# A decoder layer on one core: later context loads, a new order of block loads, and mask additions moved in GpSimd's queue

## The chip, the cores and the metric

The kernel runs on one core of one Trainium2 chip. The metric is the device time of the launch in microseconds. The engines are named as in the profile: PE is TensorE's matmul side and PEld its weight loads, DVE is VectorE, ACT is ScalarE, POOL is GpSimd, SP is SyncE, which here only issues DMAs. Each engine runs its own list of instructions in order, and the lists meet only at semaphores.

## The reference

One decoder layer on x of 8 batches by 128 tokens by 512 features, in float32:

```
x = layernorm(x + self_attention(x))          # rotary positions, causal, 32 heads of 16, 8 key/value heads
x = layernorm(x + cross_attention(x, ctx))    # 32 heads of 128, position bias per head, key mask
x = layernorm(x + expert_ffn(x))              # dense 512x512 plus 4 of 16 rank-8 experts, router softmax
```

The cross attention takes most of the time. For each head it computes q = norm(x) Wq, k = ctx Wk, v = ctx Wv, softmax(q k + bias, masked) v, and an output projection that is added into x.

## The kernel before, in words

Every matmul operand is split into a high and a low part (fp32r), and a product is three passes: hi·hi, lo·hi, hi·lo. `L1603` (`lo_op`, DVE) and `L1360` (`hi_op`, ACT) make the two parts of weight blocks.

**Stages.** First comes the self attention (up to about 200 us). Then come 16 groups `g` of two heads each. A group has four steps `s`, numbered through as `n = 4 g + s`; a step is one head on one half of the tokens. In step `n` the PE runs `scores(n)` (`L2063`), projections for the next step, `transposes(n-1)` (`L2070`), two `project_v` (`L760`), `pv(n-1)` (`L2080`) and two output products (`L2093`). Groups 0 and 1 are "plain": q and k are projected by 12 matmuls each (`L760`). Groups 2 to 15 use a scheme of Strassen's kind for q and k: seven block products p1 to p7 in place of eight (`L1936`), for which weight blocks a, b, c, d of `qk_raw` are added up by POOL (`three_turns`, `last_turn`) and sums of the token operands are needed. Their loop over `g` has 13 trips (2 to 14), and group 15 stands behind it.

**The token sums.** They are made once, by POOL, between about 210 and 301 us, while the PE works on groups 0 and 1. `k_sums` adds quarters of the context, which lie in four areas of `stage`: areas 0 and 1 are loaded by two DMAs at `L960`, areas 2 and 3 hold the raw context already. `k_first_split`, `k_second_split` and so on split a sum in two parts; SP's `keep` (`L973`) stores each in HBM as one of seven entries of `block_sums` (S1k, S2k, ..., S2q). `q_third`, `q_second`, `q_fourth`, `q_first` make the sums of the queries. A split that reuses a buffer waits for the store of its old content (`wait_kept`). The last, S2q, is written into `ring[0]` and is needed by the first p6 of group 2.

**The ring.** From group 2 on `load_sums` (POOL, issue at `L1074`, behind a tiny operation `pool_gate` at `L1073` that keeps the order) brings the entry for each product into one of two 1 MB ring buffers: S1k for product_5 of k, S4q and S4k for product_3, S3q and S3k for product_7, S2q and S2k for product_6. Each load waits for the PE to have read the buffer before.

**The masks.** `bias_mask(g, s)` (POOL, `L1048`) adds the position bias of a head to the mask. DVE's `masked_scores(n)` (`L1580`, maximum and negation at `L1585`) waits for it. DVE, ACT and PE then go on in this order in a plain step: ACT `exps(n)`, copies of q and k of step n+1, copy of the transposed probabilities `prT(n-1)`, on which `pv(n-1)` waits; DVE `normalise(n)`, then `at_lo(n-1)` and the accumulation of the outputs. In the step ahead of group 2, DVE's sums C11 and the low part of T2 stand behind `masked_scores(7)` too, and ACT's high part of T2 behind `exps(7)`; the first product_6 needs both.

**SP's queue.** It holds all the weight loads (`load_v`, `load_o`, `load_bias`, `load_block` at `L967`) and the stores, in one order written by hand, each behind semaphores that say when its buffer is free.

Of the kernel before, what the change touches and what calls it, by code (L numbers as in the profile page):

```python
# [23 lines left out]
B, T, D = 8, 128, 512  # L24
# [160 lines left out]
def f32(ap):  # L185
    return ap.bitcast(F32)
# [577 lines left out]
def layer(nc, a, sem, banks, mem, prev_a, out_d):  # L764
# [6 lines left out]
    with ExitStack() as ctx:  # L771
        xnT, acc, stage, ident, spare = mem.xnT, mem.acc, mem.stage, mem.ident, mem.spare
        cT, mask8, mask, qk_raw, v_raw, o_raw = mem.cT, mem.mask8, mem.mask, mem.qk_raw, mem.v_raw, mem.o_raw
# [33 lines left out]
        def block_of(ap, name):  # L807

            i, half = {"a": (0, 0), "b": (0, 1), "d": (1, 0), "c": (1, 1)}[name]
            return ap[i][:, :, 2 * half:2 * half + 2]  # L810
# [5 lines left out]
        def quarter(ap, chunks, half):  # L816

            return ap[:, 2 * chunks:2 * chunks + 2, half * HALF * T:(half + 1) * HALF * T]

        def area(k, dtype=F32):  # L820

            return stage[:, k * 2 * HALF * T:(k + 1) * 2 * HALF * T].bitcast(dtype).rearrange("p (c n) -> p c n", c=2)
# [7 lines left out]
        OPS = ("A11", "A22", "A12", "T2", "T1", "T3", "T4")  # L830
# [4 lines left out]
        SUMS = ("C11", "u1", "w", "C21", "C22", "z", "C12")  # L835
        FRESH_A, FRESH_B = (0, 1, 0, 1), (0, 1, 1, 0)

        def done(names, g, name):

            return len(names) * g + names.index(name) + 1 - len(names) * SEVEN  # L840
# [6 lines left out]
        def wait_kept(eng, name):  # L847
            i = BLOCKS.index(name)
            eng.wait_ge(s_kept[i % 2], 32 * (i // 2 + 1))

        def heads_of(first):

            return FRESH_A if first else FRESH_B
# [26 lines left out]
        s_c_in = sem("b_ctx_in")  # L880
# [7 lines left out]
        s_wv_h, s_wv = sem("b_wv_hi"), sem("b_wv")  # L888
# [10 lines left out]
        s_sum = [sem("b_q_product_summed"), sem("b_k_product_summed")]  # L899
        s_op_h, s_op, s_turn = sem("b_operand_hi"), sem("b_operand"), sem("b_weights_summed")  # L900
# [10 lines left out]
        def one(ap, g):  # L911
            return ap[bass.ds(g, 1)]
# [16 lines left out]
        def _(sp):  # L929
# [4 lines left out]
            def load_v(g):  # L934
                sp.dma_start(v_raw[:], one(a["wv"], g).rearrange("g p c j -> p (g c) j")).then_inc(s_v_in, 16)

            def load_o(g):
                sp.dma_start(o_raw[:], one(a["wo"], g).rearrange("g p i n -> p (g i) n")).then_inc(s_o_in, 16)

            def load_bias(g):  # L940
                sp.dma_start(bias[:], one(a["bias"], g).rearrange("g p i k -> p (g i) k")).then_inc(s_bias_in, 16)
# [13 lines left out]
            sp.wait_ge(prev_a.s_s, B * G1)  # L955
            sp.dma_start(mask8[:], a["mask"]).then_inc(s_mask_in, 16)
            load_bias(0)
            sp.wait_ge(prev_a.s_wout, B)
            for i in range(2):
                sp.dma_start(area(i), mem.context_half(a["cT"], 0)[:, 2 * i:2 * i + 2]).then_inc(s_c_in, 16)  # L960
            sp.wait_ge(prev_a.s_xnT, B)
            load_o(0)
            for i in range(2):
# [1 line left out]
            def load_block(g, name):  # L965
                i, half = {"a": (0, 0), "b": (0, 1), "d": (1, 0), "c": (1, 1)}[name]
                sp.dma_start(block_of(qk_raw, name), one(a["wqk"], g)[:, :, i, :, 2 * half:2 * half + 2]  # L967
                             .rearrange("g p q c j -> p (g q) c j")).then_inc(s_blk[name], 16)
# [7 lines left out]
            def load_experts():  # L976
# [8 lines left out]
                sp.wait_ge(s_unit[1], done(UNITS, NG - 1, "p7"))  # L985
                sp.dma_start(stage[:, wbase_at], a["wbase"]).then_inc(s_experts_in, 16)

            sp.wait_ge(s_wv, 1)
            load_v(1)
            for i in range(HG):  # L990
# [23 lines left out]
            sp.wait_ge(s_wo, 2)  # L1014
            load_o(2)
            with sp.Fori(SEVEN, NG - 1) as g:
                sp.wait_ge(s_wv, g + 1)
                load_v(g + 1)
                sp.wait_ge(s_op, done(OPS, g, "T1"))
                load_block(g + 1, "a")  # L1020
                sp.wait_ge(s_turn, done(TURNS, g, "T4"))
                load_block(g + 1, "c")
                sp.wait_ge(s_sum[1], done(SUMS, g, "C21"))
                load_block(g + 1, "d")
                load_block(g + 1, "b")
                sp.wait_ge(s_bm, TILES * g + TILES)
                load_bias(g + 1)
                sp.wait_ge(s_wo, g + 1)
                load_o(g + 1)
# [11 lines left out]
        def _(pool):  # L1041
            def bias_mask(g, s, first):
                n, i = TILES * g + s, heads_of(first)[s]
                if s == 0:
                    pool.wait_ge(s_bias_in, 16 * g + 16)
                if not first or s >= 2:
                    pool.wait_ge(s_nm, n - 1)
                nc.gpsimd.tensor_tensor(bm[:, s % 2], mask[:, HALF * (s // HG):HALF * (s // HG + 1), :],  # L1048
                                        bias[:, i:i + 1, :].broadcast_to([P, HALF, T]), ALU.add)\
                    .then_inc(s_bm, 1)  # L1050
# [3 lines left out]
            def combine(out, in0, in1, op):  # L1054
                for c in range(2):
                    made.link(nc.gpsimd.tensor_tensor(out[:, c], in0[:, c], in1[:, c], op))  # L1056

            def hi_of(out, raw):
                for c in range(2):
                    made.link(nc.gpsimd.tensor_copy(out[:, c], raw[:, c]))  # L1060

            def block_lo(name, out, raw, hi):
                for c in range(2):
                    nc.gpsimd.tensor_tensor(out[:, c], raw[:, c], hi[:, c], ALU.subtract).then_inc(s_ready, 1)  # L1064
                    pool.wait_ge(s_ready, 2 * BLOCKS.index(name) + c + 1)
# [3 lines left out]
            def load_sums(g, name, w=None, after=None):  # L1069
                k = SLOT_OF[name]  # L1070
                if after is not None:
                    pool.wait_ge(s_unit[w], done(UNITS, g, after))
                    nc.gpsimd.tensor_tensor(pool_gate[:, BLOCKS.index(name):BLOCKS.index(name) + 1], eps[:, 0:1], eps[:, 0:1], ALU.add)  # L1073
                nc.gpsimd.dma_start(mem.ring[k][:].rearrange("p q c n -> p (q c n)"), sums_d[BLOCKS.index(name)])\  # L1074
                    .then_inc(s_ring[k], 16)
# [15 lines left out]
            def k_second_split():  # L1091
                wait_kept(pool, "S1k")
                hi_of(U_.bitcast(F32R), area(3))
                block_lo("S2k", area(3, F32R), area(3), U_)

            def k_fourth_split():
                hi_of(area(2, F32R), area(1))
                block_lo("S4k", area(1, F32R), area(1), area(2))

            def k_third_split():  # L1100
                wait_kept(pool, "S2k")
                hi_of(U_.bitcast(F32R), area(0))
                block_lo("S3k", area(0, F32R), area(0), U_)

            def q_third():
                combine(area(3), f32(quarter(xnT[0], 0, 1)), f32(quarter(xnT[0], 0, 0)), ALU.subtract)
                combine(area(3), area(3), f32(quarter(xnT[1], 0, 1)), ALU.add)
                combine(area(3), area(3), f32(quarter(xnT[1], 0, 0)), ALU.subtract)

            def q_second():  # L1110
                wait_kept(pool, "S4k")
                combine(area(2), area(3), f32(quarter(xnT[0], 1, 1)), ALU.add)
                combine(area(2), area(2), f32(quarter(xnT[1], 1, 1)), ALU.add)

            def q_third_split():
                wait_kept(pool, "S3k")
                hi_of(area(0, F32R), area(3))
                block_lo("S3q", area(3, F32R), area(3), area(0))
# [5 lines left out]
            def q_first():  # L1124
                wait_kept(pool, "S3q")
                combine(area(3), area(2), f32(quarter(xnT[0], 0, 0)), ALU.add)
                combine(area(3), area(3), f32(quarter(xnT[1], 0, 0)), ALU.add)

            def q_fourth_split():
                hi_of(area(0, F32R), area(1))  # L1130
                block_lo("S4q", area(1, F32R), area(1), area(0))
# [99 lines left out]
            bias_mask(0, 3, True)  # L1231
            k_first_split()
            k_second_split()
            bias_mask(1, 0, False)
            k_fourth_split()
            k_third_split()
            bias_mask(1, 1, False)
            q_third()
            q_second()
            bias_mask(1, 2, False)  # L1240
            q_third_split()
            q_fourth()
            q_first()
            bias_mask(1, 3, False)
            q_fourth_split()
            q_first_split()
            three_turns(SEVEN)
            q_second_split()
            pool.wait_ge(s_s1q, 1)
            load_sums(SEVEN, "S2k")  # L1250

            def second_half(g):
                bias_mask(g, 0, False)
# [3 lines left out]
                load_sums(g, "S4q", 1, "p6")  # L1257

            def first_half(g):
                load_sums(g, "S4k", 1, "p5")  # L1260
                bias_mask(g, 2, False)
                load_sums(g, "S3q", 0, "p3")
                load_sums(g, "S3k", 1, "p3")
                bias_mask(g, 3, False)
# [1141 lines left out]
```

## Time and profile before

| | |
|---|---|
| median of 3 runs | 1086.76 us (1086.26 to 1087.04) |
| profiled execution, its own time | 1086.76 us |
| its span, first to last instruction | 1084.8 us |
| PE busy | 1032.6 us, 95% of the span |
| PEld, DVE, ACT, POOL busy | 896.3, 762.9, 501.6, 472.3 us |
| mean granted TensorE clock | 0.988 of full speed |

The profiled execution is as long as the median, and 1.9 us lie outside its span. PE is busy nearly throughout, so what matters is where it is not: the profile's waits and its table by stretches show that.

### The profile page before, as it was taken

How to read it: one execution, taken by the hardware profiler on the slowest of the kernel's cores; microseconds unless marked ns; L12 is line 12 of the kernel's file. 1: busy time of each engine (PE TensorE's matmuls, PEld its weight loads, DVE VectorE, ACT ScalarE, POOL GpSimd, SP SyncE). 2: the span in 40 equal slices, each digit the busy share in tenths (PEclk: the TensorE clock that was granted, in tenths of full speed). 3: DMA queues.
4: the chain of work that ended last, by engine and by line, in shares of the span. 5: the costliest groups of instructions: out<-in, count | busy, mean ns of one | idle time of the engine just before them, and what ended most of it. 6: DMA issues, size and time to landing. Idle time of an engine off the chain costs nothing.

```text
span 1084.8 us, 20552 instructions
## 1 busy us (share of the span) xinstructions
PE 1032.6 (95%) x6354; PEld 896.3 (83%) x6354; DVE 762.9 (70%) x2269; ACT 501.6 (46%) x1377; POOL 472.3 (44%) x569
## 2 busy tenths in 40 slices
PE   7899989999769999999999999999999999999995
PEld 6678767888658888888888888888888888888884
DVE  6799988654827675767576776767676767577883
ACT  4889886453414443435344434444443435343421
POOL 7576665679933242424243342423242424242142
PEclk9999989999979999999999999999999999999998
DMA  4301002233166564554637474646464554637001
GB/s 152 127 17 55 2 1 69 93 146 132 63 224 218 171 217 150 203 196 157 232 125 248 140 237 147 228 154 225 165 217 155 198 205 148 232 106 245 14 20 59
DMA packets 44988, 159.77 MB, mean 147 GB/s; under 512 B 4752, under 2 KB 21520, under 8 KB 32144
## 3 DMA queue, kind: packets, MB, share of 16 engines
q0 software_dynamic: 14384, 104.86, 27.8%
q1 hardware_dynamic: 30560, 54.37, 14.9%
q8 instruction: 22, 0.36, 0.1%
q14 instruction: 22, 0.18, 0.1%
HBM read 149.78 MB, written 9.44 MB: 147 GB/s over the span
## 4 chain that ended last, share of the span: by engine, by line
PE 75%; DVE 9%; POOL 7%; issue 5%; ACT 2%; DMA 1%; SPq 0%; POOLq 0%; DVEq 0%; ACTq 0%
PE bank L1936 25%; PE bank L760 18%; PE bank L2093 15%; PE bank L2080 5%; PE bank L2063 5%; PE bank L2111 3%; POOL stage L1056 2%; DVE sm L481 2%; PE bank L2070 2%; DVE alpha L557 1%; POOL bm L1048 1%; DMA stage<-in_wq 1%; POOL stage L1064 1%; PE bank L2149 1%; DVE mn L481 1%
## 5 line engine op out<-in xcount | busy, mean ns | idle before, releaser
L1330 ACT ACTIVATE pr<-sm,nmx 128x128 f32<-128x128 f32 x256 | 99.8, 391 | 174.0 <-DVE nmx L1585 170.0
L1048 POOL TENSOR_TENSOR bm<-mask,bias 128x512 f32<-128x512 f32 x64 | 84.6, 1322 | 169.7 <-DVE nmx L1585 158.1
L1073 POOL TENSOR_TENSOR pool_gate<-eps 128x1 f32<-128x1 f32 x96 | 37.8, 394 | 238.6 <-PE bank L1936 238.6
L1634 DVE TENSOR_TENSOR acc<-acc,bank 128x512 f32<-128x512 f32 x128 | 86.2, 684 | 78.6 <-PE bank L2093 78.5
L1936 PE MATMUL bank<-ring,wqk_hi 128*128 128x512 f32 x392 | 111.8, 407 | 14.9 <-POOL ring L1064 9.0
L1603 DVE TENSOR_TENSOR wqk_lo<-qk_raw,wqk_hi 128x512 fp32r<-128x512 f32 x98 | 106.5, 1087 | 8.6 <-ACT wqk_hi L1360 8.5
L1323 ACT COPY v<-bank 128x256 f32<-128x256 f32 x124 | 45.9, 370 | 132.3 <-PE bank L760 85.4
L2093 PE MATMUL bank<-wo_hi,at_hi 128*128 128x512 f32 x256 | 100.5, 393 | 0.3 <-DVE acc L1634 0.3
L2093 PE MATMUL bank<-wo_hi,at_lo 128*128 128x512 f32 x256 | 100.0, 391 | 0.4 <-DVE at_lo L1597 0.4
L2093 PE MATMUL bank<-wo_lo,at_hi 128*128 128x512 f32 x256 | 100.0, 390 | 0.0
L1597 DVE TENSOR_TENSOR at_lo<-bank,at_hi 128x512 fp32r<-128x512 f32 x64 | 44.0, 688 | 69.4 <-ACT at_hi L1344 69.4
L760 PE MATMUL bank<-wv_hi,cT_hi 128*128 128x256 f32 x512 | 88.8, 296 | 0.2 <-DVE wv_lo L1891 0.2
L1936 PEld LDWEIGHTS bank<-ring,wqk_hi 128*128 128x128 f32 x392 | 67.4, 191 | 24.7 <-issue 14.3
L760 PE MATMUL bank<-wv_hi,cT_lo 128*128 128x256 f32 x512 | 82.6, 284 | 0.0
L760 PE MATMUL bank<-wv_lo,cT_hi 128*128 128x256 f32 x512 | 82.3, 283 | 0.0
L760 PEld LDWEIGHTS bank<-wv_hi,cT_hi 128*128 128x128 f32 x512 | 72.7, 190 | 4.6 <-issue 0.4
L1338 ACT COPY prT<-bank 128x512 f32<-128x512 f32 x64 | 37.3, 583 | 82.9 <-PE bank L2070 82.9
L760 PEld LDWEIGHTS bank<-wv_hi,cT_lo 128*128 128x128 f32 x512 | 70.8, 192 | 0.0
L2063 PEld LDWEIGHTS bank<-kT,qT 128*128 128x128 f32 x512 | 66.7, 191 | 4.8
L760 PEld LDWEIGHTS bank<-wv_lo,cT_hi 128*128 128x128 f32 x512 | 70.4, 191 | 0.0
L2080 PE MATMUL bank<-prT,v 128*128 128x128 f32 x512 | 68.1, 276 | 0.7 <-ACT prT L1338 0.7
L2063 PE MATMUL bank<-kT,qT 128*128 128x128 f32 x512 | 67.3, 274 | 0.0
(282 smaller groups left out, 2615.1 us busy)
## 6 DMA issues: line engine op xcount, KB each, us to landing
ring<-block_sums POOLq DMA_DIRECT2D x97, 1024.0 KB, 5.1
qk_raw<-in_wqk SPq DMA_DIRECT2D x56, 256.0 KB, 5.3
o_raw<-in_wo SPq DMA_DIRECT2D x16, 512.0 KB, 3.3
v_raw<-in_wv SPq DMA_DIRECT2D x15, 512.0 KB, 4.6
block_sums<-stage SPq DMA_DIRECT2D x9, 512.0 KB, 3.6
acc<-in_x POOLq DMA_DIRECT2D x1, 2048.0 KB, 8.4
qk_raw<-in_wqk SPq DMA_DIRECT2D x4, 512.0 KB, 6.1
bias<-in_bias SPq DMA_DIRECT2D x16, 128.0 KB, 2.1
```

The costliest lines, as they stand in the source:

```text
L760: ins = nc.tensor.matmul(out, lhs, rhs, start=start and i == 0, stop=i == len(pairs) - 1)
L1048: nc.gpsimd.tensor_tensor(bm[:, s % 2], mask[:, HALF * (s // HG):HALF * (s // HG + 1), :], bias[:, i:i + 1, :].broadcast_to([P, HALF, T]), ...
L1073: nc.gpsimd.tensor_tensor(pool_gate[:, BLOCKS.index(name):BLOCKS.index(name) + 1], eps[:, 0:1], eps[:, 0:1], ALU.add)
L1323: nc.scalar.copy(v[:, b, :], PX[b % 2][:, 0:HG * DH2]).then_inc(s_vc, 1)
L1330: e = nc.scalar.activation(pr[:, s % 2, k], sm[:, s % 2, k], ACT.Exp, bias=nmx[:, s % 2, k:k + 1], accum_out=sums[:, s % 2, k:k + 1])
L1597: nc.vector.tensor_tensor(at[1][:, s // HG, i], PO[:], f32(at[0][:, s // HG, i]), ALU.subtract).then_inc(s_al, 1)
L1603: nc.vector.tensor_tensor(part_of(slot, 1), block_of(qk_raw, raw), f32(part_of(slot, 0)), ALU.subtract).then_inc(s_op, 1)
L1634: nc.vector.tensor_tensor(acc[:, b], acc[:, b], PX[b % 2][:], ALU.add).then_inc(s_acc, 1)
L1936: ins = nc.tensor.matmul((PQ, PK)[w][:], lhs, rhs, start=i == 0, stop=i == len(pairs) - 1)
L2063: ins = nc.tensor.matmul(S[s % 2][:, tok], qT[:, s % 2, tok], kT[:, s % 2, tok], start=True, stop=True)
L2080: ins = nc.tensor.matmul(PO[:, k * T:(k + 1) * T], v[:, half * HALF + k, i * DH2:(i + 1) * DH2], prT[:, k], start=True, stop=True)
L2093: ins = nc.tensor.matmul(PX[b % 2][:], at[p][:, half, i, tok], wo[q][:, i, :], start=k == 0 and (p, q) == PARTS[0], stop=k == HG - 1 and ( ...
```

## The change

It has three parts, all in the order of issue; no arithmetic is changed.

1. SP issues the two context loads into areas 0 and 1 behind `load_o(0)` and the wait for the splits of the context's second half. Before, they stood ahead of both.
2. In SP's loop the loads of the next group's v weights move from the head of the trip to behind blocks a and c. Block d waits for the low part of T3, block b for that of T4; before, both waited for the k sum C21.
3. POOL's `bias_mask` moves: `(1, 0)` from behind `k_second_split` to behind `q_third`; `(1, 1)` to behind `q_second`; `(1, 2)` to behind `q_first`; `(1, 3)` to behind the last split and the load of S2k. In the loop `(g, 2)` moves from behind the load of S4k to ahead of it.

```diff
             load_bias(0)
-            sp.wait_ge(prev_a.s_wout, B)
-            for i in range(2):
-                sp.dma_start(area(i), mem.context_half(a["cT"], 0)[:, 2 * i:2 * i + 2]).then_inc(s_c_in, 16)
             sp.wait_ge(prev_a.s_xnT, B)
             load_o(0)
             for i in range(2):
                 sp.wait_ge(s_clo[i], 2)
...
+            sp.wait_ge(prev_a.s_wout, B)
+            for i in range(2):
+                sp.dma_start(area(i), mem.context_half(a["cT"], 0)[:, 2 * i:2 * i + 2]).then_inc(s_c_in, 16)
             sp.wait_ge(s_wv, 1)
             load_v(1)
...
             with sp.Fori(SEVEN, NG - 1) as g:
-                sp.wait_ge(s_wv, g + 1)
-                load_v(g + 1)
                 sp.wait_ge(s_op, done(OPS, g, "T1"))
                 load_block(g + 1, "a")
                 sp.wait_ge(s_turn, done(TURNS, g, "T4"))
                 load_block(g + 1, "c")
-                sp.wait_ge(s_sum[1], done(SUMS, g, "C21"))
+                sp.wait_ge(s_wv, g + 1)
+                load_v(g + 1)
+                sp.wait_ge(s_op, done(OPS, g, "T3"))
                 load_block(g + 1, "d")
+                sp.wait_ge(s_op, done(OPS, g, "T4"))
                 load_block(g + 1, "b")
...
             k_second_split()
-            bias_mask(1, 0, False)
             k_fourth_split()
             k_third_split()
+            q_third()
+            bias_mask(1, 0, False)
+            q_second()
             bias_mask(1, 1, False)
-            q_third()
-            q_second()
-            bias_mask(1, 2, False)
             q_third_split()
             q_fourth()
             q_first()
-            bias_mask(1, 3, False)
+            bias_mask(1, 2, False)
             q_fourth_split()
             q_first_split()
             three_turns(SEVEN)
             q_second_split()
             pool.wait_ge(s_s1q, 1)
             load_sums(SEVEN, "S2k")
+            bias_mask(1, 3, False)
...
             def first_half(g):
+                bias_mask(g, 2, False)
                 load_sums(g, "S4k", 1, "p5")
-                bias_mask(g, 2, False)
                 load_sums(g, "S3q", 0, "p3")
```

## Rows read from the trace of the kernel before

**Rows 1.** The page's head.

```profile
span 1084.8 us, 20552 instructions
```

**Rows 2.** Busy time by stretch: start:end, length, engines (instructions), granted clock, DMA, GB/s.

```profile
245.00:285.00 40.00, 39.58 (x238) 34.59 (x237) 24.83 (x53) 17.05 (x47) 38.05 (x29) 1.00 0.30 106
285.00:325.00 40.00, 25.52 (x117) 21.39 (x116) 16.41 (x36) 8.54 (x26) 23.28 (x25) 0.83 0.50 176
510.00:560.00 50.00, 50.00 (x306) 44.37 (x305) 35.30 (x87) 20.84 (x59) 16.80 (x22) 1.00 0.54 191
```

**Rows 3.** SP's issues between 202 and 213 us: start, length, operation.

```profile
202.59 0.90 SPq L960 DMA_DIRECT2D stage<-in_cT  x2
210.84 0.34 SPq L938 DMA_DIRECT2D o_raw<-in_wo  x1
211.29 0.37 SPq L935 DMA_DIRECT2D v_raw<-in_wv  x1
```

**Rows 4.** DMAs issued between 200 and 212 us: size, median us from issue to landing.

```profile
stage<-in_cT SPq DMA_DIRECT2D x2, 512.0 KB, 4.0
...
v_raw<-in_wv SPq DMA_DIRECT2D x1, 512.0 KB, 4.1
qk_raw<-in_wqk SPq DMA_DIRECT2D x1, 512.0 KB, 7.7
```

**Rows 5.** POOL in order of time, 208 to 312 us: start, length, operation, idle before and releaser.

```profile
210.43 12.03 POOL L1056 TENSOR_TENSOR stage<-stage 128x512 f32<-128x512 f32 x8
...
238.98 1.27 POOL L1048 TENSOR_TENSOR bm<-mask,bias 128x512 f32<-128x512 f32 x1
...
248.38 1.30 POOL L1048 TENSOR_TENSOR bm<-mask,bias 128x512 f32<-128x512 f32 x1
...
258.18 2.64 POOL L1056 TENSOR_TENSOR stage<-stage,xnT_hi 128x512 f32<-128x512 f32 x2
...
311.41 1.28 POOL L1048 TENSOR_TENSOR bm<-mask,bias 128x512 f32<-128x512 f32 x1 [9.08 <-issue]
```

**Rows 6.** PE in order of time, 253 to 321 us.

```profile
253.09 1.06 PE L2080 MATMUL bank<-prT,v 128*128 128x128 f32 x8
...
301.67 2.04 PE L1936 MATMUL bank<-ring,wqk_hi 128*128 128x512 f32 x4 [8.96 <-POOL ring L1064]
...
311.15 1.17 PE L1936 MATMUL bank<-ring,wqk_hi 128*128 128x512 f32 x4 [1.43 <-DVE wqk_lo L1603]
...
320.52 1.48 PE L1936 MATMUL bank<-ring,wqk_hi 128*128 128x512 f32 x4 [4.10 <-DMA ring<-block_sums]
```

**Rows 7.** DVE at the start of masked_scores(4).

```profile
245.87 0.28 DVE L1580 CUSTOM_DVE_ANT_0 sm<-bank,bm 128x128 f32<-128x128 f32 x1 [0.21 <-issue]
```

**Rows 8.** POOL in a trip of the loop, 522 to 549 us.

```profile
522.15 0.58 POOL L1074 DMA_DIRECT2D ring<-block_sums  x1
...
527.18 0.58 POOL L1074 DMA_DIRECT2D ring<-block_sums  x1
527.78 1.30 POOL L1048 TENSOR_TENSOR bm<-mask,bias 128x512 f32<-128x512 f32 x1
...
548.30 1.17 POOL L1073 TENSOR_TENSOR pool_gate<-eps 128x1 f32<-128x1 f32 x1
```

**Rows 9.** DVE in the same trip, 526 to 530 us.

```profile
526.71 0.17 DVE L1585 TENSOR_SCALAR nmx<-mx 128x4 f32<-128x4 f32 x1
...
527.60 2.04 DVE L1603 TENSOR_TENSOR wqk_lo<-qk_raw,wqk_hi 128x512 fp32r<-128x512 f32 x1
```

**Rows 10.** PE in the same trip: the two parts of product_3.

```profile
530.87 1.18 PE L1936 MATMUL bank<-ring,wqk_hi 128*128 128x512 f32 x4
...
533.79 1.08 PE L1936 MATMUL bank<-ring,wqk_hi 128*128 128x512 f32 x4
```

**Rows 11.** Landing of the ring load issued at 522.15 us.

```profile
ring<-block_sums POOLq DMA_DIRECT2D x1, 1024.0 KB, 7.5
```

**Rows 12.** Landing of the ring load issued at 527.18 us.

```profile
ring<-block_sums POOLq DMA_DIRECT2D x1, 1024.0 KB, 5.1
```

## Prediction

> **What bounds the kernel now.** I read the page's head, then the table by stretches, then the waits of the stretches in which PE is not full, then single queues in order of time. The profiled execution takes 1086.76 us, which is also the median of the runs, so sums are made against 1086.76; its span is 1084.8 us [rows 1] and 1.96 us lie around it. In the loop of groups PE is busy 50.00 of 50 us [rows 2]: nothing there can be won by an earlier mask or load, but a transfer that lands late costs its lateness once per trip. Between 245 and 285 us PE is full as well. Between 285 and 325 us it is busy 25.5 of 40 us, at a granted clock of 0.83 of 2.4 GHz [rows 2]. PE's queue names three waits there: 8.96 us until POOL has written the last token sum, S2q; 1.43 us; 4.10 us until the S1k ring load lands [rows 6]. So POOL's chain of token sums, from 210.43 us on [rows 5], sets when group 2 starts, and behind the two long waits PE is slow: four matmuls take 2.04 us at 301.67 and 1.17 us at 311.15 [rows 6], half the clock against the full one. By that pace, and with less than full pace already at 320.52 (1.48 us for four), I put the cost of the low clock at about 2.6 us after the first wait and 1.6 us after the second, both estimates.
>
> **Part 1, the context loads.** They are issued at 202.59 [rows 3] and land after 4.0 us [rows 4], before POOL asks for them: `k_sums` starts at 210.43 straight behind a mask [rows 5]. After the change they follow `load_o(0)` at 210.84, so they take the places of v at 211.29 and of the first qk load, 0.4 us later [rows 3]. The second in line landed after 4.1 us, the third after 7.7 [rows 4]; the cT pair, two of a kind, landed after 4.0, so I lean to the low end for the third too and take 5.0 us, an estimate: 211.7 + 5.0 = 216.7. Bounds: 215.4 and 219.4. `k_sums` then starts 6.3 us late (5.0 to 9.0), and nothing hides this, since POOL's chain is what PE waits for later. The three weight loads that now stand behind the context pair go to ACT work that has time; I cost them at nothing, and if they ran out of cover they would delay step 2 by about the 0.9 us that the pair needs to issue.
>
> **Part 3, the masks of group 1.** Mask (1,0), at 238.98 before, comes after the fourth and third splits and `q_third`. From 238.98 + 1.27 to 258.18 less the mask of 1.30 at 248.38 [rows 5] is 16.6 us of work. So it starts at 238.98 + 16.6 + 6.3 = 261.9 and ends at 263. DVE wanted it at 245.87 [rows 7]: `masked_scores(4)` starts 17 us late. Behind it in DVE's queue stand the sums and the low parts of the outputs, and behind `exps(4)` in ACT's the copies of q, k and prT(3). PE takes prT(3) at `pv(3)`, at 253.09 [rows 6], 7.2 us after the masked scores began. That chain holds some 3 us of copies with waits on PE, which are over by then, so it shortens to 4 to 5 us: `pv(3)` starts at about 267. PE stands for 14 us where it had been full. Such a stop lowers the clock as the one of 8.96 us did: 2.6 us more.
>
> From there to the wait for S2q PE has 301.67 - 8.96 - 253.09 = 39.6 us of work, so it is ready at 267 + 39.6 + 2.6 = 309. POOL meanwhile is done with S2q at 301.6 + 6.3 less the 1.3 of mask (1,3), about 306.5. Then comes mask (1,3), to 308. `masked_scores(7)`, `exps(7)`, prT(6) and the low part of T2 hang on it, about 5 us by the durations of before, and the first product_6 needs T2. It starts at about 313.5 in place of 301.67: +11.8 us. Against this the later waits go: S2k has long landed (-1.4). S1k is issued behind mask (2,0), which waited 9.08 us for its bias [rows 5]; by the same distances it is issued at about 317 and lands at 322, and PE asks at 325 (-4.1). The second low stretch goes with its wait (-1.6), and the stop before product_6 is 4.5 us in place of 9, so its low stretch should cost 1.6 in place of 2.6 (-1.0). 11.8 - 1.4 - 4.1 - 1.6 - 1.0 = +3.7; POOL's operations beside DVE's (up to 2.2 in place of 1.3 us) may fall better or worse by 1 us, and since a few of the stretched ones lie in the work moved, I take **+3 us**, with ends 0 (landing 215.4, clean POOL) and +6.
>
> **Parts 2 and 3 in the loop.** Two ring loads have a deadline. S4q is issued at 522.15 [rows 8], lands 7.5 us later [rows 11], at 529.65, and product_3 of q starts at 530.87 [rows 10]: 1.2 us to spare. S4k is issued at 527.18 [rows 8], lands after 5.1 [rows 12], at 532.28, and product_3 of k starts at 533.79 [rows 10]: 1.5 us to spare.
>
> S4q: SP's trip now issues blocks a and c and then 512 KB of v right beside it; before, v went out elsewhere. S4q's 7.5 us against 5.1 for S4k is what 512 KB of blocks a and c beside it cost, 2.4 us; v is as many bytes in larger rows, so half of that, 1.2 us. S4q lands at 530.85, on its deadline: late by 0 to 1.2 us.
>
> S4k: it now stands behind mask (g,2), which waits for the maxima that end at 526.9 [rows 9] and takes 1.30 [rows 8]: 528.3. Its gate follows. Where a gate came straight behind a POOL operation while DVE waited for operands in SBUF it took 1.17 us, not 0.2 [rows 8], and DVE's low part of T3, which took 2.04 us beside the mask [rows 9], is then waiting too. So the issue is at 528.4 to 529.0. Block d now goes out within a microsecond of it (its landing share: 0 to 1.2 us, half of what a and c cost S4q). S4k lands between 533.5 and 535.3, against 533.79: a stall between none and 1.5 us per trip.
>
> The page SBUF — State Buffer of the Trainium skill (section "SBUF: two separate sides") says of this pair of engines that one instruction holds the shared port to its end while the other engine's fully blocks. By that the gate would wait for T3 and S4k would be the later of my two issues; the 1.17 us row agrees. The page DMA: Bandwidth & Descriptors (section "Queues, rings and completion order") says that an engine takes turns between the queues it has work for, packet by packet, so v and S4q would share and S4q pay for v; in the trace that is the 7.5 beside the 5.1 us.
>
> The two stalls lie 2.9 us apart on one engine, so the larger one counts, not the sum. I take 0.5 us (ends 0 and 1.5) times 13 trips = **+6.5 us** (0 to 19.5). v, d and b themselves have most of a trip until their readers: nothing.
>
> **Sum.** 1086.76 + 3 + 6.5 = 1096.
>
> **Rivals.**
> (a) The loop stays free: S4q and S4k land by their deadlines. For it: both had more than 1 us to spare in the trip shown. Then only the token sums count: 1086.76 + 3 = 1090 (1087 to 1093).
> (b) The stalls only trade places: the 14 us stop in group 1 replaces 14.5 us of stops and 4.2 of low clock, and the new low stretches are short. 1086.8, give or take 2.
> (c) Faster: the moved masks start the last sum earlier. It takes `k_sums` to start nearly on time; every microsecond of its 6.3 that is not lost comes off the result, and below a delay of about 3 us the kernel is faster than before, at none by 3: 1083.5. Against it: the loads cannot be issued before 210.84 and no 512 KB load landed in under 4 us.
> (d) The loop is hit fully, 1.5 us per trip: 1086.76 + 3 + 19.5 = 1109.
>
> **Chances.** Forecast (both, 0.2 to 1.2 us per trip, 1092 to 1106) 0.42; (a) 0.24; (b) 0.13; (c) 0.11; (d) 0.10. The range that leaves out (c)'s lower half, half of (d) and tails is 1085 to 1107; given the forecast's own mechanism it is 1092 to 1106. 0.2% (2.2 us) is about what the measurement can tell from no change. Slower: 0.42, 0.10 and most of (a), 0.16: 0.68. Same: most of (b) and the rest of (a): 0.20. Faster: 0.12.
>
> **What would show it.** `k_sums` starts near 216.7. `bias_mask(1,0)` ends near 263, PE waits some 14 us ahead of `pv(3)` and later 4 to 5 us ahead of the first ring product, with the last mask as the cause; the wait for S1k is gone. In the loop PE waits for ring loads ahead of product_3, and a trip grows from its present length by about 0.5 us. I am wrong if the pair lands near 214 or earlier, if POOL's order leaves mask (1,0) before 255, or if the loop shows no wait (a) or one above 1.2 us (d).

## The result, and the profile after

The changed kernel takes 1127.65 us (median of 4 runs, 1125.17 to 1130.65) against 1086.71 us: 1.0378 times as long, 95% interval 1.0353 to 1.0404. The forecast was 1096 and its range ended at 1107. The direction and the places of the loss were forecast; its size in the loop was not, and the time lies outside the range. The profiled execution took 1122.91 us, a span of 1121.0, so it shows 36 of the 41 us.

The stretches that answer to [rows 2]:

```profile
245.00:285.00 40.00, 26.06 (x148) 23.19 (x147) 10.86 (x31) 8.57 (x27) 37.72 (x33) 0.83 0.36 132
285.00:325.00 40.00, 34.93 (x185) 30.33 (x184) 20.38 (x45) 15.17 (x38) 25.26 (x25) 0.91 0.38 134
510.00:560.00 50.00, 47.58 (x293) 42.10 (x292) 30.78 (x84) 19.70 (x58) 14.24 (x20) 1.00 0.51 172
```

PE has lost 13.5 busy us between 245 and 285, has won 9.4 back by 325, and in the loop it is no longer full. SP's queue at the place of [rows 3]:

```profile
209.61 0.33 SPq L938 DMA_DIRECT2D o_raw<-in_wo  x1
210.05 0.90 SPq L987 DMA_DIRECT2D stage<-in_cT  x2
210.99 0.47 SPq L935 DMA_DIRECT2D v_raw<-in_wv  x1
```

POOL, at the places of [rows 5] and on to the S1k load:

```profile
216.97 13.95 POOL L1057 TENSOR_TENSOR stage<-stage 128x512 f32<-128x512 f32 x8 [7.73 <-DMA stage<-in_cT]
...
261.65 1.26 POOL L1049 TENSOR_TENSOR bm<-mask,bias 128x512 f32<-128x512 f32 x1
...
314.13 1.27 POOL L1049 TENSOR_TENSOR bm<-mask,bias 128x512 f32<-128x512 f32 x1 [5.81 <-issue]
...
317.95 0.58 POOL L1075 DMA_DIRECT2D ring<-block_sums  x1
```

PE, answering to [rows 6]: every idle time above half a microsecond between 245 and 345 us.

```profile
267.38 2.07 PE L2081 MATMUL bank<-prT,v 128*128 128x128 f32 x8 [13.94 <-ACT prT L1339]
313.41 2.04 PE L1937 MATMUL bank<-ring,wqk_hi 128*128 128x512 f32 x4 [5.07 <-DVE wqk_lo L1604]
336.25 1.20 PE L1937 MATMUL bank<-ring,wqk_hi 128*128 128x512 f32 x4 [1.31 <-DMA ring<-block_sums]
```

The three waits of before are replaced by a stop of 13.94 us ahead of `pv(3)` and one of 5.07 ahead of the first ring product. The third row is the first sign of the loop's trouble: product_3 of k (the block product that reads S4k) waits in group 2 for that load.

A trip of the loop, POOL's queue, answering to [rows 8] (line numbers are one higher after the change):

```profile
534.41 0.58 POOL L1075 DMA_DIRECT2D ring<-block_sums  x1
539.24 1.29 POOL L1049 TENSOR_TENSOR bm<-mask,bias 128x512 f32<-128x512 f32 x1 [4.25 <-DVE nmx L1586]
540.50 0.63 POOL L1074 TENSOR_TENSOR pool_gate<-eps 128x1 f32<-128x1 f32 x1
541.07 0.58 POOL L1075 DMA_DIRECT2D ring<-block_sums  x1
```

S4k goes out 6.66 us behind S4q in place of 5.03. SP's queue in the same trip (the pairs are blocks a and c, then d and b, each row with the start of the first of the two):

```profile
533.49 1.04 SPq L964 DMA_DIRECT2D qk_raw<-in_wqk  x2
534.72 0.35 SPq L935 DMA_DIRECT2D v_raw<-in_wv  x1
541.26 2.58 SPq L964 DMA_DIRECT2D qk_raw<-in_wqk  x2
```

The landings, answering to [rows 11, 12]: S4q issued at 534.41, then S4k issued at 541.07.

```profile
ring<-block_sums POOLq DMA_DIRECT2D x1, 1024.0 KB, 8.8
```

```profile
ring<-block_sums POOLq DMA_DIRECT2D x1, 1024.0 KB, 7.8
```

And PE, answering to [rows 10]:

```profile
543.38 1.20 PE L1937 MATMUL bank<-ring,wqk_hi 128*128 128x512 f32 x4
...
548.90 1.20 PE L1937 MATMUL bank<-ring,wqk_hi 128*128 128x512 f32 x4 [2.42 <-DMA ring<-block_sums]
```

541.07 + 7.8 = 548.87, and PE starts at 548.90. Against the distances of before, S4k's issue is 1.63 us later and its landing 2.7 us longer; 1.5 us were to spare.

### The profile page after: what moved, and what is told of

It reads as the page before. It is cut to its first block, busy times and chain, and to the rows that moved or that the text cites. A ratio compares the mean times of both kernels' runs of the same rounds, so it can differ in the third digit from the quotient of the medians.

```text
span 1121.0 us, 20550 instructions
## 1 busy us (share of the span) xinstructions
PE 1039.2 (93%) x6354; PEld 898.1 (80%) x6354; DVE 745.1 (66%) x2269; ACT 501.1 (45%) x1377; POOL 476.7 (43%) x569
## 4 chain that ended last, share of the span: by engine, by line
PE 47%; issue 12%; DMA 8%; POOL 3%; DVE 1%; ACT 0%; POOLq 0%
PE bank L1937 18%; PE bank L2094 11%; DMA ring<-block_sums 8%; PE bank L760 7%; PE bank L2064 3%; PE bank L2112 3%; PE bank L2081 2%; PE bank L2071 2%; POOL pool_gate L1074 1%; POOL ring L1075 1%; POOL bm L1049 1%; PE bank L2150 1%; PE bank L2106 0%; PE bank L2161 0%; DVE cT_lo L1815 0%
## 5 line engine op out<-in xcount | busy, mean ns | idle before, releaser
L1074 POOL TENSOR_TENSOR pool_gate<-eps 128x1 f32<-128x1 f32 x96 | 44.0, 459 | 205.5 <-PE bank L1937 205.5
L1604 DVE TENSOR_TENSOR wqk_lo<-qk_raw,wqk_hi 128x512 fp32r<-128x512 f32 x98 | 92.5, 945 | 9.3 <-ACT wqk_hi L1361 9.3
L2081 PEld LDWEIGHTS bank<-prT,v 128*128 128x128 f32 x512 | 65.1, 195 | 17.6 <-ACT prT L1339 16.3
```

Source lines behind the costliest of these rows:

```text
L1604: nc.vector.tensor_tensor(part_of(slot, 1), block_of(qk_raw, raw), f32(part_of(slot, 0)), ALU.subtract).then_inc(s_op, 1)
L2081: ins = nc.tensor.matmul(PO[:, k * T:(k + 1) * T], v[:, half * HALF + k, i * DH2:(i + 1) * DH2], prT[:, k], start=True, stop=True)
```

## The experiments

Each kernel was timed against the kernel before on the same chip. For the loop a second measure was taken from each profile: the issue times of S4q for groups 3 to 15, 13 issues and so 12 distances. Their mean is the length of a trip. The landings of S4q and S4k are means over groups 3 to 14. The two stalls are the means by which the distances from product_5 to product_3 of q, and from product_3 of q to product_3 of k, exceed those of before (5.57 and 2.92 us, the same in every trip). For the changed kernel the first and the last of these issues are

```profile
375.53 0.58 POOL L1075 DMA_DIRECT2D ring<-block_sums  x1
...
1015.56 0.58 POOL L1075 DMA_DIRECT2D ring<-block_sums  x1
```

and (1015.56 - 375.53) / 12 = 53.34 us. For the kernel before they are

```profile
369.73 0.58 POOL L1074 DMA_DIRECT2D ring<-block_sums  x1
...
979.41 0.58 POOL L1074 DMA_DIRECT2D ring<-block_sums  x1
```

and (979.41 - 369.73) / 12 = 50.81 us.

**The two halves of the change.** `sums_phase_only` is the kernel before with the context loads and the four masks of group 1 moved; `loop_only` has the rest, the three moves in the loop.

```diff
 # loop_only: the group 1 part of both queues stays as before
             with sp.Fori(SEVEN, NG - 1) as g:
-                sp.wait_ge(s_wv, g + 1)
-                load_v(g + 1)
...
                 load_block(g + 1, "c")
-                sp.wait_ge(s_sum[1], done(SUMS, g, "C21"))
+                sp.wait_ge(s_wv, g + 1)
+                load_v(g + 1)
+                sp.wait_ge(s_op, done(OPS, g, "T3"))
                 load_block(g + 1, "d")
+                sp.wait_ge(s_op, done(OPS, g, "T4"))
                 load_block(g + 1, "b")
...
             def first_half(g):
+                bias_mask(g, 2, False)
                 load_sums(g, "S4k", 1, "p5")
-                bias_mask(g, 2, False)
```

> Kernel before with the context loads and the group 1 masks moved as in the change, the loop left as it was. Theory A (the loop makes most of the loss, the sums phase adds about 5 us): 1090 to 1093 us, PE stop of about 14 us ahead of pv(3), no DMA wait ahead of product_3. Rival B (the later phase of group 2 makes the ring loads late, whatever SP and POOL issue in the loop): 1115 or more.

> Kernel before with the three moves in the loop alone (v load, block loads, mask (g,2)). Theory A: 13 trips by 2.5 to 2.8 us, 1119 to 1124 us. Rival B: less than 1095.

Measured: `sums_phase_only` 1091.85 us, ratio 1.0051 (1.0031 to 1.0070), no DMA wait ahead of product_3 and trips of 50.81 us as before. `loop_only` 1114.84 us, ratio 1.0278 (1.0215 to 1.0341), trips of 53.16 us. Rival B falls: the phase of group 2 does nothing to the trips. The loop is the larger part by five to one. Its 28.6 us are below the 33 to 38 expected; its four runs spread over 15 us, against 4 for the kernel before, and go with the mean granted clock: 1110.48 us at 0.986, 1114.75 and 1114.93 at 0.984 and 0.983, 1125.16 at 0.976.

**The loop's moves, one and two at a time.** Three moves, all eight combinations counting before and `loop_only`.

```diff
 # v_only
-                sp.wait_ge(s_wv, g + 1)
-                load_v(g + 1)
...
                 load_block(g + 1, "c")
+                sp.wait_ge(s_wv, g + 1)
+                load_v(g + 1)
 # blocks_only
-                sp.wait_ge(s_sum[1], done(SUMS, g, "C21"))
+                sp.wait_ge(s_op, done(OPS, g, "T3"))
                 load_block(g + 1, "d")
+                sp.wait_ge(s_op, done(OPS, g, "T4"))
                 load_block(g + 1, "b")
 # mask_only
+                bias_mask(g, 2, False)
                 load_sums(g, "S4k", 1, "p5")
-                bias_mask(g, 2, False)
```

> Only the v load moved behind block c in the loop. Theory A (no single move is enough, S4k is late because its issue, the v load and block d add up): S4q lands after 8.8 us in place of 7.5 with 8.7 at its disposal, 0 to 0.3 us per trip, 1087 to 1091. Rival C (the v load beside the ring loads is the main cause by itself): 1105 or more.

> Only blocks d and b issued earlier, at T3 and T4. Theory A: S4k is issued at its old time, over 2 us ahead of block d, lands after 5.1 to 6.3 us of the 6.6 at its disposal: 1087 to 1089. Rival D (block d with its small rows beside S4k is the main cause): its 5.1 us become 7.8, 1.2 us late per trip, 1102.

> Only mask (g,2) ahead of the S4k load in the loop. S4k is then issued 3.5 us after product_5 of k starts in place of 1.9, and product_3 of k asks 8.5 us after that start. Theory A2 (the lateness of the issue and a longer landing beside the v load add up): with its undisturbed 5.1 us the load is only 0.1 to 0.4 us late per trip, 1087 to 1091 us. Rival E (the later issue is the main cause by itself): 1.6 us per trip, 1105 or more.

> The v load and mask (g,2) moved, the block loads as before. Theory A2: S4k is issued 3.5 us after product_5 starts and takes 6.2 to 7 us, 1.3 to 2 us late per trip: 1104 to 1112 us. Rival D2 (block d beside S4k is needed for the large stalls of 2.4 to 2.8 us): near the sum of the single moves, 1097 to 1101.

> The block loads and mask (g,2) moved, v at its old place. Theory A2: S4k issued late, block d issued 0.2 us behind it but no v beside them; landing 5.1 to 6.3, 0.1 to 1.2 us late per trip: 1090 to 1101. Rival D2: 1.5 us per trip or more, 1106 or above.

> The v load and the block loads moved, mask (g,2) behind S4k as before. Theory A2: as with v alone, 1094 to 1099 us. Rival D2: block d finds S4k still on its way because of v, 1104 or more.

| kernel | median, us | ratio (95%) | trip, us | S4q lands after | S4k issued after S4q | S4k lands after | stall q, k |
|---|---|---|---|---|---|---|---|
| before | 1086.2 to 1086.7 | 1 | 50.81 | 7.4 | 5.03 | 5.2 | 0, 0 |
| blocks_only | 1087.08 | 1.0007 (0.9997 to 1.0016) | 50.81 | 6.7 | 5.03 | 5.2 | 0, 0 |
| mask_only | 1090.46 | 1.0037 (1.0027 to 1.0047) | 51.11 | 7.0 | 6.66 | 5.1 | 0, 0.19 |
| v_only | 1096.30 | 1.0105 (1.0078 to 1.0132) | 51.41 | 8.3 | 5.03 | 6.9 | 0.21, 0.32 |
| v_blocks | 1096.15 | 1.0086 (1.0069 to 1.0102) | 51.73 | 8.4 | 5.04 | 7.3 | 0.25, 0.58 |
| blocks_mask | 1102.52 | 1.0149 (1.0132 to 1.0166) | 52.20 | 6.7 | 6.66 | 6.2 | 0, 1.27 |
| v_mask | 1104.38 | 1.0180 (1.0125 to 1.0236) | 52.44 | 8.1 | 6.66 | 6.1 | 0.12, 1.01 |
| loop_only | 1114.84 | 1.0278 (1.0215 to 1.0341) | 53.16 | 8.1 | 6.66 | 6.8 | 0.17, 1.70 |
| the change | 1127.65 | 1.0378 (1.0353 to 1.0404) | 53.34 | 8.7 | 6.66 | 7.1 | 0.40, 1.75 |

A trip of `v_only` shows what had not been counted. S4q is issued at 421.77 and lands after 6.2 us; S4k, issued 5.04 us later at its old place, has

```profile
ring<-block_sums POOLq DMA_DIRECT2D x1, 1024.0 KB, 7.3
```

and PE waits for it:

```profile
434.11 1.20 PE L1936 MATMUL bank<-ring,wqk_hi 128*128 128x512 f32 x4 [0.53 <-DMA ring<-block_sums]
```

v itself, issued at 422.72, lands after 6.9 us, at 429.6, so it is still under way when S4k is issued. The v load delays both ring loads, the one beside which it is issued and the next. Theory A's 1087 to 1091 us for `v_only` was wrong by 5 us or more for this reason; rival C, that v alone does it (1105 or more), was wrong too. Block loads issued early cost nothing that can be told (rival D falls), and cost 12 us once the mask has pushed S4k to their side (`blocks_mask` less `mask_only`): S4k then lands after 6.2 in place of 5.1 us. `mask_only` kills rival E: the later issue, 1.63 us, eats the time to spare and little more. For the pairs A2 held in `v_blocks` and at the low edge of its span in `v_mask`; `blocks_mask`, 1102.52 us, came 1.5 us above its span, between A2 and D2: block d beside S4k costs more than A2 had, and less than D2.

The runs of `blocks_mask` lie within 0.6 us of each other though PE waits for S4k in every trip, so waiting for a DMA does not by itself make the times spread. The widest spreads are those of kernels with v beside the ring loads and the mask moved (`v_mask` 12 us, `loop_only` 15).

**Where v stands.** Is it the place beside these two loads or v's being late? `change_v_last` is the whole change with the v load behind block b; `v_last` does that to the kernel before.

```diff
-                sp.wait_ge(s_wv, g + 1)
-                load_v(g + 1)
...
                 load_block(g + 1, "b")
+                sp.wait_ge(s_wv, g + 1)
+                load_v(g + 1)
```

> The whole change, with the v load moved once more, from behind block c to behind block b. Theory (v costs because it shares the DMA engines with the S4q and S4k loads, both at once): the loop costs what block d and the mask cost without v, 16 us, plus 5.5 of the sums phase: 1105 to 1111 us, S4k lands after about 6.2 us. Rival H (any later place of v costs, because ACT gets it later or because SP's queue is longer): near the whole change, 1120 or more.

> Kernel before with v alone moved to the end of the block loads, where it lies beside the S3k load. Theory: S3k has some microseconds to spare, so nothing is late, 1085 to 1088 us. Rival H: 1092 or more, as with v behind block c.

Measured: 1109.12 us, ratio 1.0205 (1.0188 to 1.0223), trips of 52.15 us, S4k landing after 6.2 us; and 1086.63 us, ratio 1.0002 (0.9992 to 1.0011), trips of 50.81. It is the place: v may be later still at no cost. In `v_last` it is issued 1.9 us behind S3k, and S3k lands after 5.3 us as it did before, so there it delays nothing that the trace shows; that S3k would have had time for a delay, as was expected, was not put to the test.

**The two moves of the sums phase.**

```diff
 # context_only
-            sp.wait_ge(prev_a.s_wout, B)
-            for i in range(2):
-                sp.dma_start(area(i), ...)      # to behind load_o(0) and the waits for s_clo
 # group1_masks_only
             k_second_split()
-            bias_mask(1, 0, False)              # and (1, 1), (1, 2), (1, 3), as in the change
```

> Only the two context loads moved. Theory F (POOL's chain of token sums sets the start of group 2, so its 6 to 7 us late start comes out in full): 1091 to 1094 us, the wait for S2q grows from 9 to some 15 us. Rival G (the delay sinks into PE's idle time in group 2): 1086 to 1088.

> Only the four masks of group 1 moved. Theory F: with the sums on time the stop ahead of pv(3) is 7 us in place of 14, and the later waits of 9.0, 1.4 and 4.1 us mostly go: 1 to 4 us faster, 1082 to 1086. Rival G: the moved masks are the cause of the loss of the sums phase, 1090 or more.

Measured: `context_only` 1094.56 us, ratio 1.0069 (1.0052 to 1.0086). `group1_masks_only` 1084.74 us, ratio 0.9982 (0.9971 to 0.9993): the moved masks by themselves make the kernel faster. PE's waits between 245 and 345 us, first in `context_only`, then in `group1_masks_only`:

```profile
PE bank L1936 <- POOL ring L1064: 15.5, 1, 15.5
PE bank L1936 <- DMA ring<-block_sums: 4.3, 1, 4.3
PE bank L1936 <- DVE wqk_lo L1603: 1.4, 1, 1.4
```

```profile
PE bank L2080 <- ACT prT L1338: 8.1, 1, 8.1
PE bank L1936 <- DVE wqk_lo L1603: 4.8, 1, 4.8
```

In `context_only` `k_sums` starts at 218.64 and the first ring product at 309.34, in an execution that was 0.57 us ahead of that of before at the mask in front of `k_sums`: 8.8 and 8.2 us late. So the late sums come out nearly in full, as theory F has it, though the time is 0.6 us above its span. And with the sums on time the masks trade 14.5 us of waits for 12.9. 0.69% less 0.18% is the 0.51% of both together.

**A faster kernel.** Before the change, mask (2,0) starts at 311.41 after 9.08 us of waiting [rows 5]. Its bias is issued behind the store of S2q, at 302.28, and lands 9.0 us later, at 311.28, though the buffer is free much earlier (in `early_bias` the same load goes out at 290.90). S1k waits behind that mask.

```diff
 # early_bias
+            sp.wait_ge(s_bm, TILES * 2)
+            load_bias(2)
+            sp.wait_ge(s_wo, 2)
+            load_o(2)
             keep("S2q", ...)
-            sp.wait_ge(s_bm, TILES * 2)
-            load_bias(2)
-            sp.wait_ge(s_wo, 2)
-            load_o(2)
 # early_bias_kept has this as well, on POOL
-            wait_kept(pool, "S2q")
-            second_half(SEVEN)
+            bias_mask(SEVEN, 0, False)
+            last_turn(SEVEN)
+            bias_mask(SEVEN, 1, False)
+            wait_kept(pool, "S2q")
+            load_sums(SEVEN, "S1k", 0, "p6")
+            load_sums(SEVEN, "S4q", 1, "p6")
```

> Kernel before with load_bias(2) and load_o(2) issued ahead of the store of S2q. Before, mask (2,0) waited 9.1 us for this bias. Theory: S1k is issued at about 311 in place of 315.3 and lands as PE asks for it, the wait of 4.1 us and its slow stretch go: 1080 to 1084 us. Rival: the store of S2q holds mask (2,0) nearly as long, 1085 to 1087.

> As early_bias, and masks (2,0), (2,1) and last_turn ahead of the wait for the store of S2q, so that only the S1k load waits for it. Theory: S1k is issued at about 307.5, a further 0 to 1 us, 1080 to 1083 us. Rival: no gain over early_bias, since PE asks for S1k only at 316.3.

Measured: 1084.95 us, ratio 0.9984 (0.9972 to 0.9995), and 1080.21 us, ratio 0.9946 (0.9929 to 0.9963). In `early_bias` mask (2,0) starts as the store of S2q lands, and S1k is late still; its rival was nearer than the theory:

```profile
308.08 1.26 POOL L1048 TENSOR_TENSOR bm<-mask,bias 128x512 f32<-128x512 f32 x1 [4.81 <-DMA block_sums<-ring]
```

In `early_bias_kept` only S1k's load waits for the store, goes out at 307.02, and PE's wait for it is gone. It beats both kernels.

## Why the prediction was wrong

**Part 1, the context loads: the mechanism right, the landing too short.** `k_sums` starts at 216.97 (forecast 216.7), but that agreement is luck. This execution was 1.2 us ahead of that of before by then (`load_o(0)` at 209.61 for 210.84), so the delay is some 7.8 us, between the 6.3 taken and the end of 9.0: the second load of the pair landed after 6.3 us, not 5.0. In `sums_phase_only` the delay is 8.1 us. Alone (`context_only`) the move costs 7.5 us by the ratio (0.69%) and 8.4 by the medians, for 8.8 us of delay, so little of it is hidden, as said. Rival (c) was argued with "no 512 KB load landed in under 4 us"; in the trace of before, `load_o(0)`, issued at 210.84, did:

```profile
o_raw<-in_wo SPq DMA_DIRECT2D x1, 512.0 KB, 3.3
```

**Part 3, the masks of group 1: right, and its sum a little low.** Mask (1,0) runs from 261.65 to 262.9 (forecast 261.9 to 263), PE stops for 13.94 us (14), `pv(3)` starts at 267.38 (267), the first ring product at 313.41 (313.5), S1k is issued at 317.95 (317), and the waits for S2k and S1k are gone. The term was +3 us with ends 0 and +6; `sums_phase_only` gives +5.5 (0.51%). The missing 2.5 us are covered by two sizes: the delay of `k_sums`, 1.5 to 1.8 us more than taken (part 1), and the low clock, taken 1.0 us cheaper after a stop of 5 us than after 9, which cost as much (2.04 us for four matmuls in both). Rival (c), that the masks would win where the sums are on time, is the sign that `group1_masks_only` shows: 0.18% faster.

**The loop: the step that failed.** It is the term of 0.5 us per trip, where a trip grew by 2.53 us, and in it the lateness of S4k. The prediction costed v against S4q alone ("S4q: SP's trip now issues ... 512 KB of v right beside it"), let S4k pay only for block d, and took the sum near the early end of its own bounds. By the trips:

- S4k's issue: 1.2 to 1.8 us later was forecast, 1.63 measured. The gate behind the mask took 0.63 us in place of 0.18. The page SBUF — State Buffer of the Trainium skill (section "SBUF: two separate sides") has one engine's instruction hold the shared port to its end; by that rule the gate waits for DVE's T3 operation, and the trace agrees: the gate runs from 540.50 to 541.13, and the low part of T3 ends at 541.08.

```profile
539.86 1.22 DVE L1604 TENSOR_TENSOR wqk_lo<-qk_raw,wqk_hi 128x512 fp32r<-128x512 f32 x1
```

- S4k's landing, block d's share: 0 to 1.2 us was forecast, 1.1 measured (`blocks_mask` against `mask_only`, 6.2 against 5.1).
- S4k's landing, v's share: nothing was forecast. With S4k at its old place `v_only` measures 6.9 against 5.2, 1.7 us. With the mask moved it is less: 7.1 in the change against 6.2 in `change_v_last`, 0.9 us. S4k is issued 1.63 us later there, when less of v is left: from its issue to v's landing it is some 2.3 us, in `v_only` some 3.7 (estimates from v's issue 0.3 us behind S4q and its median landings of 8.7 and 8.4 us).
- Together: S4k lands after 7.1 us, 1.8 more, and is issued 1.63 later, against 1.5 us to spare: 1.9 to 2.0 us late per trip. The two stalls, 0.40 and 1.75, are 2.15. Without v (`change_v_last`) a trip is 1.34 us longer than before, with it 2.53: the later issue and block d make a little more than half of the growth, v the rest.
- S4q, 0 to 1.2 us late by forecast, costs 0.40. That the larger of the two counts and not the sum held too: S4k's lateness against PE's old schedule covers both.

Twelve trips grew by 2.53 us each, 30.4 us; S4q of group 3 is issued 5.8 us later (375.53 for 369.73), which holds the sums phase and group 2. Together they are the 36.2 us by which the span grew. Between the 2.15 of stalls and the 2.53 lie 4.6 us over the 12 trips. The prediction put nothing in the loop for the low clock, and that is an estimated 3 us of them: three stretches of 50 us have a granted clock of 0.99, 0.98 and 0.97 in place of 1.00 (below). Even by its own bounds the 0.5 was low: the issue at 528.4 to 529.0 and a landing of 5.1 to 6.3 centre on 0.6 to 0.7. `blocks_mask`, which has no v, already loses 1.27, with both near their late ends (1.63 of 1.2 to 1.8, 6.2 of 5.1 to 6.3).

Rival (d), 1.5 us in every trip, was the case nearest to what happened, given 0.10, and it fell short as well. What stays open is why the whole change costs 3.8% where its halves cost 0.5% and 2.8%. The longer runs go with a lower granted clock: the profiled execution of the change, 1122.91 us, has a mean of 0.985, its four timed runs, 1125.17 to 1130.65 us, have 0.978 to 0.980, and in `v_mask` too the longest run has the lowest clock (1113.55 us at 0.980, 1101.61 at 0.988). It is not so everywhere: in `v_only` the longest run has the highest (1101.35 us at 0.990). What makes the clock fall in one run and not in the next, and how much of the time it accounts for, was not tested.

## What to carry to other kernels

A transfer that is moved meets not only the transfer that is issued beside it but also the next one, if that is issued while the moved one is still under way: list, for each transfer on the path, everything in flight until it lands, and set the sum against the time to spare. Moves that are free one by one need not be free together; here 0.1% and 0.4% became 1.5%, because one shifted a load to where the other had put its traffic. And late stops can be traded for an earlier one at no cost, or a small gain (12.9 us of waits for 14.5, 0.18% faster), so long as the chain that ends the last of them is not itself delayed.

## What the runs showed of the hardware

A stop of 2.60 us in the loop was followed by slow matmuls, 1.90 us for four in place of 1.20. After one of 2.24 us the first four took 1.20 and those behind them were slow (0.92 us for two in place of 0.63), and after stops of 2.42 and 2.53 us none was slow, so the length of the stop alone does not decide it:

```profile
548.90 1.20 PE L1937 MATMUL bank<-ring,wqk_hi 128*128 128x512 f32 x4 [2.42 <-DMA ring<-block_sums]
...
762.95 1.90 PE L1937 MATMUL bank<-ring,wqk_hi 128*128 128x512 f32 x4 [2.60 <-DMA ring<-block_sums]
```

The granted clock of the stretch with the 2.60 us stop is 0.97 of 2.4 GHz, that of the one ahead of it 0.98 and of the one before that 0.99; the other stretches of the loop have 1.00:

```profile
710.00:760.00 50.00, 49.97 (x300) 44.12 (x299) 33.93 (x87) 20.47 (x58) 16.65 (x21) 0.98 0.48 163
760.00:810.00 50.00, 47.40 (x271) 41.28 (x271) 30.54 (x80) 19.11 (x55) 15.47 (x19) 0.97 0.50 165
```

In the kernel before every stretch of 50 us from 360 to 960 us has 1.00, with PE busy for all of it.

The 512 KB v load landed after a median of 8.7 us in the changed kernel, issued 0.3 us behind the 1 MB load of S4q in most trips, against 4.6 in the kernel before, where it was issued 5.7 us behind a ring load that had landed. In `v_only` (median 8.4) it delayed S4q by 0.9 us (8.3 for 7.4) and S4k by 1.7 (6.9 for 5.2). Issued 1.9 us behind S3k it landed after a median of 6.4 us and delayed S3k by nothing (`v_last`).
